# Second bound taken later, and a new order of the last projection rounds and the first ten exponential groups

## The chip, the cores and the metric

One Trainium2 chip, eight cores. Every core runs the same program on its own share of the work and none waits for another. The metric is device time in microseconds of the slowest core, lower is better. Each core has TensorE (PE, matrix products into PSUM), VectorE (DVE), ScalarE (ACT), GpSimd (POOL) and SyncE (SP, which issues the large transfers). PSUM has eight banks of 128 x 512 float32.

## The reference

One transformer layer on x of shape (2, 4096, 2048): attention with low-rank queries and keys, then a feed-forward layer with quantized weights and activations, each followed by a residual sum and a layer norm. The change touches the first part only:

```python
cq = layer_norm(x @ w_dq, gamma_q);  q = cq @ w_uq            # 16 heads, 96 + 32 (rope)
ckv_kr = x @ w_dkv                                            # 128 + 64 (rope)
ckv = layer_norm(ckv_kr[..., :128], gamma_kv); kv = ckv @ w_ukv
scores = einsum(q, k) / sqrt(128);  scores = where(causal, -inf, scores)
out = einsum(softmax(scores), v) @ w_o
x = layernorm(x + out);  x = layernorm(x + ffn(x))
```

The kernel does not take the row maximum of the scores. It subtracts a bound from them instead, the product of the largest norm of a query and the largest norm of a key, which the softmax divides out again. The bound is computed twice: once for the query rows of rounds 0 to 4, once for those of rounds 5 to 7.

## The kernel before

Each core owns every fourth query row of one sequence, 8 blocks (rounds) of 128 rows, and computes all 4096 keys for itself. Every engine has one queue that it works off in the order written; engines wait for each other by counting semaphores.

**The projection** has 8 rounds r of 512 tokens. `main(r, k)` on PE multiplies a quarter of x (a 1 MB piece, landed in one of five ring buffers and cast to bf16 by POOL, L498) with both down-projections. Then ACT takes squares for the norm (`squares`, L1528) and the reciprocal root (`rstd`, L1535 and L1537); DVE scales (`scaled`, giving z, L1115 and L1118) and rotates (`krope`); PE transposes (`turn`), multiplies up (`knope`, `uq_inner`, `uq_outer`), ACT and DVE copy (`keys` L1553, `queries` L1569, `qrope`), PE transposes the queries (`qturn`, L653), both copy them out (`qcopy`). For the bound, ACT (in rounds 6 and 7 partly POOL) squares keys and queries (`ksquare` L1562, `qsquare` L1548), PE sums the squares over the head into PSUM bank 7 (`norms(r)`: the keys of round r and the queries of round r-1, L668 and L671), and DVE takes the maximum (`nred`, L1159). These steps are woven over rounds by hand.

**The bound** b is made by `bound_of(b)` on DVE (L1168, L1169, L1171: maximum, copy, product into `rt`), `root(b)` on ACT (L1575, L1577), `bound_rows(b)` on DVE (L1176), `bound(b)` on PE (L684, spreads it over the partitions) and `bound_spread(b)` on DVE (L1183, into `negB`). The second one needs `norms(8)`, the query norms of round 7, so it can't be made before the projection is over.

**Attention** has 197 groups k, each of up to three 128 x 512 tiles of scores of one n (n = 4 x query block + key head, 32 of them). `scores(k)` on PE (L749, mask L752) fills PSUM, `exps(k)` on ACT (L1620) takes the exponential into one of three buffers `e`, `values(k)` on PE (L773) multiplies with z into the bank of n. After an n's last group, DVE copies that bank to `obe` (`unnormed(n)`, L1239). The first `values` of the next n waits for that copy, and `scores(10)` waits for `unnormed(3)`. Groups 0 to 9 are written out by hand among the last steps of the projection. From k = 8 on a loop does, on PE, `scores(k+2)`, one small job in bank 7, and `values(k)`; `scores(k+2)` waits for `exps(k)`. The small jobs are listed in a table `BANK7` by the function `bank7_turns`: `sums` (L801, row sums), `spread` (L812), `unit` (L787, a piece of w_uv times w_o), `norms(8)` as "qnorm" at k = 18 and `bound(1)` as "bound" at k = 23. Each waits for the reader of the job before. POOL casts the pieces of w_o (L549) for the units; its third and fourth cast wait for `norms(8)`.

After it come the output projection (L871), the first layer norm, and the feed-forward part (L925, L1012), in which PE is busy nearly all the time.

The diff touches the tables at L97 to L132, PE at L724 to L857, DVE at L1199 to L1292 and ACT at L1590 to L1640.

Of the kernel before, what the change touches and what calls it, by code (L numbers as in the profile page):

```python
# [90 lines left out]
PAIRS = attention_pairs()  # L91
# [4 lines left out]

EARLY = 2 * SPLIT  # L97
LOOP_AT = 8
QNORM_AT, BOUND_AT = 18, 23


def bank7_turns():
    turns, sum_at = {QNORM_AT: ("qnorm", 7), BOUND_AT: ("bound", 1)}, {}
    ends = {k: n for n, k in LAST_OF.items()}
    first, last = BOUND_AT + 5, len(PAIRS) - 3
    units, sums = 0, 0
    due = {k + 2: n for n, k in LAST_OF.items() if 4 <= n < 31}
    norms = [(what, n) for n in range(4) for what in ("sums", "spread")]
    for k in range(EARLY, len(PAIRS) + 4):
        if k in due:  # L110
            norms += [("sums", due[k]), ("spread", due[k])]
        goal = 64 * (k - first) / (last - first)
        seam = k - 1 in ends
        want = units < 64 and k >= first and units < goal + 2
        if k in turns:
            pass
        elif seam and want:
            turns[k] = ("unit", units)
        elif norms:
            turns[k] = norms.pop(0)  # L120
        elif want and (k - 1 not in turns or units < goal):
            turns[k] = ("unit", units)
        if turns.get(k, ("",))[0] == "unit":
            units += 1
        if k not in turns and k >= BOUND_AT - 4 and not seam and k not in ends and sums < 32 and 2 * sums < units + 6:
            sum_at[k] = sums
            sums += 1
    assert units == 64 and not norms, (units, norms)
    return turns, sum_at
# [44 lines left out]
def _write(c):  # L174
# [27 lines left out]
    with top:  # L202
# [211 lines left out]
        with nc.Block() as blk:  # L414
# [160 lines left out]
            def _(e):  # L575
# [147 lines left out]
                main(7, 3)  # L723
                uq_outer(6)  # L724
                bound(0)
                uq_inner(6)


                def scores(k):
# [86 lines left out]


                scores(0)
                norms(6)
                turn(7)  # L820
                qturn(6)
                scores(1)
                values(0)
                scores(2)
                knope(7)
                values(1)
# [10 lines left out]
                scores(7)  # L837
                qturn(7)
                scores(8)
                norms(7)  # L840
                scores(9)
                values(6)
                values(7)
                NP_ = len(PAIRS)
                for k in range(LOOP_AT, NP_):
# [210 lines left out]
            def _(v):  # L1056
# [64 lines left out]
                def zturned(r):  # L1121
                    v.wait_ge(pe1, c("pe1", "T", r))
                    if r:
                        v.wait_ge(pe1, c("pe1", "kn", r - 1))
                    done1(v.tensor_copy(zT[:], bankb(4)[:, 0:512]), "zT", r)
# [72 lines left out]
                    cqturned(r - 1)  # L1198
                krturned(4)  # L1199
                qrope(4)  # L1200
                scaled(5)
                krope(5)
                qcopy(4)
                zturned(5)
                nred(4)
                cqturned(5)
                krturned(5)
                qrope(5)
                scaled(6)
                krope(6)  # L1210
                qcopy(5)
                nred(5)
                zturned(6)
                bound_of(0)
                krturned(6)
                cqturned(6)
                bound_rows(0)
                bound_spread(0)
                qrope(6)
# [51 lines left out]
                unnormed(3)  # L1271
                o_at = {LAST_OF[n] + 1: n for n in range(4, 32)}
                for k in range(LOOP_AT, len(PAIRS) + 1):
                    if k == QNORM_AT + 2:
                        bound_of(1)
                    elif k == QNORM_AT + 4:
                        bound_rows(1)
                    if k in o_at:
                        unnormed(o_at[k])
                    what, n = BANK7.get(k, ("", 0))  # L1280
                    if what == "unit":
                        wunit(n)
                    elif what == "sums":
                        weigh(n)
                    elif what == "spread":
                        normed(n)
                    elif what == "qnorm":
                        nred(8)
                    elif what == "bound":
                        bound_spread(n)  # L1290
                    if k in SUM_AT:
                        wsums(SUM_AT[k])  # L1292
# [221 lines left out]
            def _(a):  # L1514
# [65 lines left out]
                for r in range(1, 6):  # L1580
                    if r >= 2:
                        queries(r - 2)
                    rstd(r - 1)
                    if r >= 2:
                        ksquare(r - 2)
                        qcopy(r - 2)
                        qsquare(r - 2)
                    keys(r - 1)
                    squares(r)
                rstd(5)  # L1590
                queries(4)
                ksquare(4)
                qcopy(4)
                qsquare(4)
                keys(5)
                squares(6)
                rstd(6)
                queries(5)
                ksquare(5)
                qcopy(5)  # L1600
                qsquare(5)
                root(0)
# [30 lines left out]
                exps(6)  # L1633
                exps(7)
                exps(8)
                qcopy(7)
                for k in range(9, len(PAIRS)):
                    exps(k)
                    if k == QNORM_AT + 2:
                        root(1)  # L1640


# [185 lines left out]
```

## Time and profile before

| | |
|---|---|
| median of 3 runs (lowest, highest) | 1016.1 us (1015.78, 1016.44) |
| the profiled execution | 1016.32 us |
| its span on the slowest core, core 0 | 1014.6 us |
| spans of the eight cores | 1009.2 to 1014.6 us |
| PE busy | 943.1 us (93%) |
| ACT busy | 495.4 us (49%) |
| DVE busy | 603.8 us (60%) |
| POOL busy | 282.0 us (28%) |

The busy share is a mean over stages. The profile's slices show that PE is busy for less than 90% in the first 150 us and for 90% or more in nearly all slices after that. The profiled execution's time is 1.7 us longer than the span, which is what lies around the program's first and last instruction. TensorE's granted clock is 1.00 at 2.4 GHz and 0.50 at 1.2 GHz; a value between is a mean over a stretch.

### The profile page before, as it was taken

How to read it: one execution, taken by the hardware profiler on the slowest of the kernel's cores; microseconds unless marked ns; L12 is line 12 of the kernel's file. 1: busy time of each engine (PE TensorE's matmuls, PEld its weight loads, DVE VectorE, ACT ScalarE, POOL GpSimd, SP SyncE). 2: the span in 40 equal slices, each digit the busy share in tenths (PEclk: the TensorE clock that was granted, in tenths of full speed). 3: DMA queues.
4: the chain of work that ended last, by engine and by line, in shares of the span. 5: the costliest groups of instructions: out<-in, count | busy, mean ns of one | idle time of the engine just before them, and what ended most of it. 6: DMA issues, size and time to landing. Idle time of an engine off the chain costs nothing.

```text
span 1014.6 us, 16430 instructions; the slowest of 8 cores (1009.2 to 1014.6 us)
## 1 busy us (share of the span) xinstructions
PE 943.1 (93%) x5296; PEld 475.7 (47%) x5376; DVE 603.8 (60%) x820; ACT 495.4 (49%) x561; POOL 282.0 (28%) x169
## 2 busy tenths in 40 slices
PE   1688888999999999999999999999999999999996
PEld 1566744444444444444444444444444444444444
DVE  4255654466766655238888855555568997633444
ACT  0277876899899999944351233334313650000001
POOL 3777553112212212000010222222233124322200
PEclk9899999999999999999999999999999999999998
DMA  9999925179999985558887558877738744644044
GB/s 285 340 339 329 339 96 166 34 217 308 324 296 336 335 266 180 155 177 279 277 275 278 188 186 290 273 263 264 261 142 256 241 166 128 204 166 167 1 167 166
DMA packets 32480, 232.36 MB, mean 229 GB/s; under 512 B 3600, under 2 KB 3728, under 8 KB 4496
## 3 DMA queue, kind: packets, MB, share of 16 engines
q1 hardware_dynamic: 30672, 220.82, 65.4%
q10 hardware_dynamic: 1584, 9.44, 2.6%
q0 software_dynamic: 144, 1.05, 0.3%
q8 instruction: 48, 0.79, 0.3%
q14 instruction: 32, 0.26, 0.1%
HBM read 218.71 MB, written 12.58 MB: 228 GB/s over the span
## 4 chain that ended last, share of the span: by engine, by line
PE 77%; DMA 8%; ACT 4%; DVE 4%; issue 4%; POOL 1%; SPq 0%; DVEq 0%; ACTq 0%; POOLq 0%
PE ps L925 19%; PE ps L1012 16%; PE ps L773 10%; PE ps L749 10%; PE ps L871 6%; PE ps L982 5%; DMA ring<-w_pc 5%; DMA ring<-x_pc 3%; PE ps L787 3%; PE ps L595 2%; ACT e L1620 2%; ACT kf L1553 1%; PE ps L671 1%; PE ps L1031 1%; PE ps L812 1%
## 5 line engine op out<-in xcount | busy, mean ns | idle before, releaser
L1620 ACT ACTIVATE e<-ps,negB 128x1536 bf16<-128x1536 f32 (+3 forms) x197 | 268.9, 1403 | 27.2 <-PE ps L752 13.8
L560 POOL TENSOR_SCALAR wq<-ring 128x2048 bf16<-128x2048 int32 x64 | 126.1, 1981 | 412.3 <-DVE ring L1318 201.9
L925 PE MATMUL ps<-xqA,wq 128*128 128x512 bf16 x1024 | 222.0, 379 | 1.1 <-ACT xqA L1654 1.1
L1012 PE MATMUL ps<-wq,hT 128*128 128x512 bf16 x721 | 158.2, 379 | 0.8
L925 PEld LDWEIGHTS ps<-xqA,wq 128*128 128x128 bf16 x1024 | 100.1, 98 | 121.2 <-issue 1.5
L749 PE MATMUL ps<-q,kf 128*128 128x512 bf16 (+3 forms) x568 | 150.0, 362 | 5.5 <-ACT e L1620 3.9
L773 PE MATMUL ps<-e,zt 128*128 128x512 bf16 (+3 forms) x554 | 142.8, 363 | 7.1 <-DVE obe L1239 2.1
L1012 PEld LDWEIGHTS ps<-wq,hT 128*128 128x128 bf16 x736 | 72.0, 98 | 86.8
L549 POOL CAST wob<-ring 128x2048 bf16<-128x2048 f32 x32 | 59.7, 1893 | 188.9 <-PE ps L787 183.7
L871 PE MATMUL ps<-wp,q 128*128 128x512 bf16 x500 | 111.2, 379 | 0.6
L1685 ACT ACTIVATE rl<-ps 128x512 f32<-128x512 f32 x64 | 38.2, 597 | 149.0 <-PE ps L925 132.9
L1386 DVE TENSOR_TENSOR hmx<-ps,hmx 128x512 f32<-128x512 f32 x62 | 42.8, 691 | 83.5 <-ACT rl L1685 83.4
L595 PE MATMUL ps<-wdkvb,xT 128*128 128x192 bf16 x512 | 57.4, 254 | 31.4 <-DVE wukb L1083 20.1
L749 PEld LDWEIGHTS ps<-q,kf 128*128 128x128 bf16 x576 | 55.2, 98 | 66.7 <-issue 20.6
L1728 ACT ACTIVATE mv<-mv,eps 128x1 f32<-128x1 f32 x8 | 2.4, 295 | 169.2 <-DVE mv L1503 169.2
L773 PEld LDWEIGHTS ps<-e,zt 128*128 128x128 bf16 x576 | 50.1, 98 | 59.1 <-issue 17.1
L871 PEld LDWEIGHTS ps<-wp,q 128*128 128x128 bf16 x512 | 49.7, 98 | 58.1
L498 POOL CAST xT<-ring 128x2048 bf16<-128x2048 f32 x32 | 63.4, 1981 | 40.0 <-DMA ring<-x_pc 38.1
L1262 DVE TENSOR_REDUCE wsum<-ring 128x1 f32<-128x2048 f32 x32 | 72.9, 2278 | 0.5 <-DMA ring<-w_pc 0.5
L1257 DVE CAST wp<-ps 128x512 bf16<-128x512 f32 x64 | 44.2, 691 | 37.7 <-PE ps L787 35.8
L1318 DVE TENSOR_SCALAR ring<-ring,rsdnv 128x2048 int32<-128x2048 f32 x32 | 52.1, 1637 | 16.1 <-DMA ring<-w_pc 16.1
L595 PEld LDWEIGHTS ps<-wdkvb,xT 128*128 128x128 bf16 x512 | 41.9, 101 | 37.4 <-issue 34.9
(173 smaller groups left out, 1016.5 us busy)
## 6 DMA issues: line engine op xcount, KB each, us to landing
ring<-w_pc SPq DMA_DIRECT2D x128, 1024.0 KB, 8.5
ring<-x_pc SPq DMA_DIRECT2D x32, 1024.0 KB, 13.8
ring<-wo_pc SPq DMA_DIRECT2D x32, 1024.0 KB, 9.4
out_own<-y SPq DMA_DIRECT2D x7, 1024.0 KB, 3.9
y<-x_own SPq DMA_DIRECT2D x5, 1024.0 KB, 11.0
y<-x_dram ACTq DMA_DIRECT2D x4, 1024.0 KB, 9.9
x_dram<-yt ACTq DMA_DIRECT2D x3, 1024.0 KB, 12.0
yt<-x_own SPq DMA_DIRECT2D x2, 1024.0 KB, 24.0
```

Source lines behind the costliest of these rows:

```text
L498: p.tensor_copy(xT[n % 6][:], ring[SLOT[("x", n)]][:]).then_inc(pool1, 1)
L549: p.tensor_copy(wob[n % 4][:], ring[SLOT[("wo", n)]][:]).then_inc(pool2, 1)
L560: p.tensor_scalar(wq[n % 8][:], ringi[SLOT[("wf", n)]][:], 1.0, -1.0, op0=ALU.min, op1=ALU.max).then_inc(pool4_, 1)
L595: i = e.matmul(ps[:, o_:o_ + 192], xT[n % 6][:, q_ * 512 + j * P:q_ * 512 + (j + 1) * P], wdkvb[:, dc * 192:(dc + 1) * 192], start=dc == 0 ...
L749: i = e.matmul(ps[:, at0 + o_:at0 + o_ + w], Kf[:, ko:ko + P], rhs, start=True, stop=not p_.diag)
L773: i = e.matmul(dst, zt[:, kt * P:(kt + 1) * P], E[k % 3][:, o_:o_ + w], start=p_.first and a == 0, stop=p_.last and a == len(p_.tiles) - 1)
L871: i = e.matmul(bank(k), Q4[t][:, h * P:(h + 1) * P], Wp[h][:, k * 512:(k + 1) * 512], start=h == 0, stop=h == H - 1)
L925: i = e.matmul(bank(bnk), wq[n % 8][:, k % 4 * 512 + b * P:k % 4 * 512 + (b + 1) * P], ap3(xqA, half * 4 * D + k * P, [[OWN * D, P], [D, 4 ...
L1012: i = e.matmul(bank(DOWN_BANK[oc][q]), hT[:, kb * 1024 + q * P:kb * 1024 + (q + 1) * P], wq[n % 8][:, k % 4 * 512:(k % 4 + 1) * 512], star ...
L1262: done2(v.tensor_reduce(wsum[:, k:k + 1], ring[SLOT[item]][:], axis=AX.X, op=ALU.add, apply_absolute_value=True), "ws", k)
L1318: done(v.tensor_scalar(ringi[s_][:], ring[s_][:], (rsupv if n < 32 else rsdnv)[:], None, op0=ALU.mult), "wint", n)
L1620: a.activation(E[k % 3][:, 0:p_.width], ps[:, at0:at0 + p_.width], AF.Exp, scale=CSC, bias=negB[:, p_.n:p_.n + 1]).then_inc(act2, 1)
```

## The change

No instruction is added or taken out. The same work stands in another order on PE, ACT, DVE and (by the shared table) in bank 7.

```diff
-QNORM_AT, BOUND_AT = 18, 23
+QNORM_AT, ROOT_AT, BOUND_AT = 18, 27, 32
+UNITS_AT = 28
@@ bank7_turns
-    first, last = BOUND_AT + 5, len(PAIRS) - 3
+    first, last = UNITS_AT, len(PAIRS) - 3
@@ PE
                 bound(0)
-                uq_inner(6)
...
                 scores(0)
+                uq_inner(6)
                 norms(6)
                 turn(7)
                 qturn(6)
+                values(0)
                 scores(1)
-                values(0)
...
                 scores(8)
+                values(6)
+                scores(9)
                 norms(7)
-                scores(9)
-                values(6)
                 values(7)
@@ DVE (round 6; the same two swaps in round 5)
-                scaled(6)
                 krope(6)
+                scaled(6)
                 qcopy(5)
                 nred(5)
                 zturned(6)
                 bound_of(0)
+                cqturned(6)
                 krturned(6)
-                cqturned(6)
@@ DVE, loop
-                    if k == QNORM_AT + 2:
+                    if k == ROOT_AT - 4:
                         bound_of(1)
-                    elif k == QNORM_AT + 4:
+                    elif k == ROOT_AT + 3:
                         bound_rows(1)
@@ ACT
+                queries(4)
                 rstd(5)
-                queries(4)
...
-                rstd(6)
                 queries(5)
                 ksquare(5)
+                rstd(6)
                 qcopy(5)
...
                 exps(8)
+                exps(9)
                 qcopy(7)
-                for k in range(9, len(PAIRS)):
+                for k in range(10, len(PAIRS)):
                     exps(k)
-                    if k == QNORM_AT + 2:
+                    if k == ROOT_AT:
                         root(1)
```

In the table of bank 7, `bound(1)` leaves k = 23 for k = 32, and the `sums` and `spread` that stood between move up by one place each; the units stay where they were. The stream of transfers keeps its order.

ACT in round 6, before (`sqA` are the squares, `rsA` the reciprocal root, `qtok` the copied queries):

```order
L1528 ACTIVATE sqA,ssq<-ps 128x128 x5
L1535 ACTIVATE rsA<-ssq,eps 128x5
L1537 ACTIVATE rsA<-rsA 128x5
L1569 ACTIVATE qtok<-ps 128x16x32 x3
L1562 ACTIVATE ksq<-kf 128x2048
L1541 ACTIVATE q_5_48<-ps 128x1024
```

and now:

```order
L1529 ACTIVATE sqA,ssq<-ps 128x128 x5
L1570 ACTIVATE qtok<-ps 128x16x32 x3
L1563 ACTIVATE ksq<-kf 128x2048
L1536 ACTIVATE rsA<-ssq,eps 128x5
L1538 ACTIVATE rsA<-rsA 128x5
L1542 ACTIVATE q_5_48<-ps 128x1024
```

The reciprocal root went behind the copies of the queries and the squares of the keys.

ACT around the second root, before: it stands behind the exponentials of group 20, ahead of those of group 21 (1280 wide, the first of n = 8).

```order
L1620 ACTIVATE e_61<-ps,negB 128x1024
L1575 ACTIVATE rt<-rt 4x3
L1577 ACTIVATE rt<-rt 4x3
L1620 ACTIVATE e_59<-ps,negB 128x1280
L1620 ACTIVATE e_60<-ps,negB 128x1536
L1620 ACTIVATE e_61<-ps,negB 128x1536
```

and now it stands behind those of group 27:

```order
L1621 ACTIVATE e_61<-ps,negB 128x1024
L1621 ACTIVATE e_59<-ps,negB 128x1280
L1621 ACTIVATE e_60<-ps,negB 128x1536
L1621 ACTIVATE e_61<-ps,negB 128x1536
L1621 ACTIVATE e_59<-ps,negB 128x1024
L1621 ACTIVATE e_60<-ps,negB 128x1280
L1621 ACTIVATE e_61<-ps,negB 128x1536
L1621 ACTIVATE e_59<-ps,negB 128x1536
L1576 ACTIVATE rt<-rt 4x3
L1578 ACTIVATE rt<-rt 4x3
L1621 ACTIVATE e_60<-ps,negB 128x1024
```

Seven groups of exponentials moved ahead of the root.

PE at `norms(7)`, before (after `scores(8)`; `ksq`, `qsq` are the norms' inputs, `e,zt` is `values`, `q,kf` is `scores`):

```order
L668 MATMUL ps<-ksq,constb 128x512
L671 MATMUL ps<-qsq,constb 128x512
...
L749 MATMUL ps<-q_1_44,kf 128x256
L752 MATMUL ps<-constb 128x4x32
L749 MATMUL ps<-q_1_44,kf 128x128
L752 MATMUL ps<-constb 128x128
L773 MATMUL ps<-e_59,zt 128x512
L773 MATMUL ps<-e_59,zt 128x4x96
L773 MATMUL ps<-e_60,zt 128x4x64
L773 MATMUL ps<-e_60,zt 128x4x32
```

and now:

```order
L773 MATMUL ps<-e_59,zt 128x512
L773 MATMUL ps<-e_59,zt 128x4x96
L749 MATMUL ps<-q_1_44,kf 128x256
L752 MATMUL ps<-constb 128x4x32
L749 MATMUL ps<-q_1_44,kf 128x128
L752 MATMUL ps<-constb 128x128
L669 MATMUL ps<-ksq,constb 128x512
L672 MATMUL ps<-qsq,constb 128x512
...
L773 MATMUL ps<-e_60,zt 128x4x64
L773 MATMUL ps<-e_60,zt 128x4x32
```

`norms(7)` moved behind `values(6)` and `scores(9)`, next to `values(7)`.

## Rows read from the trace of the kernel before

**Rows 1.** PE's waits, 100 to 200 us: who waited for whom, us, times, longest.

```profile
PE ps L749 <- ACT e L1620: 3.5, 3, 2.7
```

**Rows 2.** Timeline of core 0: start, us, engine, line, operation [idle before <- releaser].

```profile
121.92 0.22 DVE L1171 TENSOR_SCALAR rt<-qm,kmx 4x5 f32<-4x5 f32 x1
...
162.77 3.73 POOL L549 CAST wob<-ring 128x2048 bf16<-128x2048 f32 x2 [5.16 <-PE ps L671]
...
164.85 1.67 DVE L1171 TENSOR_SCALAR rt<-qm,kmx 4x3 f32<-4x3 f32 x1
...
166.61 0.20 ACT L1575 ACTIVATE rt<-rt 4x3 f32<-4x3 f32 x1 [3.90 <-DVE rt L1171]
...
168.63 0.81 PE L749 MATMUL ps<-q,kf 128*128 128x512 bf16 x3 [2.66 <-ACT e L1620]
```

**Rows 3.** Timeline of core 0, PE: first tile of groups 21 and 25.

```profile
163.02 0.38 PE L749 MATMUL ps<-q,kf 128*128 128x512 bf16 x1
...
172.96 0.50 PE L749 MATMUL ps<-q,kf 128*128 128x512 bf16 x1
```

**Rows 4.** Timeline of core 2, PE: first tile of groups 21, 25, 29 and 33.

```profile
163.21 0.38 PE L749 MATMUL ps<-q,kf 128*128 128x512 bf16 x1
...
171.69 0.38 PE L749 MATMUL ps<-q,kf 128*128 128x512 bf16 x1
...
178.04 0.38 PE L749 MATMUL ps<-q,kf 128*128 128x512 bf16 x1
...
184.13 0.38 PE L749 MATMUL ps<-q,kf 128*128 128x512 bf16 x1
```

**Rows 5.** Busy time by stretch, core 0: PE, PEld, DVE, ACT, POOL, then clock, DMA.

```profile
130.00:135.00 5.00, 4.88 (x40) 2.81 (x38) 2.53 (x7) 2.39 (x4) 0.00 (x0) 0.78 0.81 282
...
170.00:175.00 5.00, 5.00 (x26) 2.70 (x25) 0.91 (x3) 3.19 (x3) 0.00 (x0) 0.68 0.73 205
```

**Rows 6.** The same view of core 2.

```profile
170.00:175.00 5.00, 5.00 (x36) 2.66 (x35) 1.29 (x5) 4.28 (x5) 0.00 (x0) 1.00 0.63 198
```

**Rows 7.** The same view of core 1.

```profile
130.00:135.00 5.00, 4.65 (x43) 2.82 (x42) 3.78 (x8) 3.56 (x6) 0.55 (x1) 1.00 0.93 314
```

**Rows 8.** Timeline of core 0, ACT in round 6.

```profile
114.11 0.30 ACT L1535 ACTIVATE rsA<-ssq,eps 128x5 f32<-128x5 f32 x1
...
114.64 1.57 ACT L1569 ACTIVATE qtok<-ps 128x512 bf16<-128x512 f32 x3
...
116.09 1.92 ACT L1562 ACTIVATE ksq<-kf 128x2048 bf16<-128x2048 bf16 x1
```

**Rows 9.** Timeline of core 0: PE from `qturn(5)` on, and POOL's last cast of x.

```profile
116.80 1.06 PE L653 MATMUL ps<-constb,qtok 128*128 128x128 bf16 x16
...
118.48 0.38 PE L671 MATMUL ps<-qsq,constb 128*128 128x512 bf16 x1 [0.62 <-ACT ksq L1562]
...
119.09 1.89 POOL L498 CAST xT<-ring 128x2048 bf16<-128x2048 f32 x1 [1.50 <-DMA ring<-x_pc]
```

**Rows 10.** Timeline of core 0, PE at `norms(6)` and `qturn(6)`.

```profile
128.48 0.38 PE L668 MATMUL ps<-ksq,constb 128*128 128x512 bf16 x1 [2.25 <-ACT rsA L1535]
...
132.56 1.07 PE L653 MATMUL ps<-constb,qtok 128*128 128x128 bf16 x16
```

**Rows 11.** Timeline of core 1, the same two.

```profile
129.16 0.38 PE L668 MATMUL ps<-ksq,constb 128*128 128x512 bf16 x1 [2.25 <-ACT rsA L1535]
...
131.99 1.07 PE L653 MATMUL ps<-constb,qtok 128*128 128x128 bf16 x16
```

**Rows 12.** Timeline of core 0 around `unnormed(3)` and `scores(10)`.

```profile
145.22 0.68 DVE L1159 TENSOR_REDUCE km<-ps 36x1 f32<-36x512 f32 x1 [1.53 <-PE ps L671]
...
146.04 0.69 DVE L1239 CAST obe<-ps 128x512 bf16<-128x512 f32 x1
...
146.88 0.59 PE L749 MATMUL ps<-q,kf 128*128 128x512 bf16 x2 [0.94 <-DVE obe L1239]
```

**Rows 13.** Spans and mean granted clock by core.

```profile
core 0: 1014.6 us, clock 0.991
...
core 2: 1012.9 us, clock 0.991
```

More of the change, by code:

```diff
@@ L124, in bank7_turns @@
             units += 1
-        if k not in turns and k >= BOUND_AT - 4 and not seam and k not in ends and sums < 32 and 2 * sums < units + 6:
+        if k not in turns and k >= UNITS_AT - 9 and not seam and k not in ends and sums < 32 and 2 * sums < units + 6:
             sum_at[k] = sums
@@ L1200, in _ @@
                 qrope(4)
+                krope(5)
                 scaled(5)
-                krope(5)
                 qcopy(4)
                 zturned(5)
+                cqturned(5)
                 nred(4)
-                cqturned(5)
                 krturned(5)
                 qrope(5)
+                krope(6)
                 scaled(6)
-                krope(6)
                 qcopy(5)
```

## The prediction, on record before the changed kernel ran

> **What bounds the kernel now.** I read the slices of the page first: PE is nearly always busy after 150 us, so an order change before that can only win PE's waits there, and what it wins must then be carried by PE to the end. I did not find a later stretch in which anything but PE's own work would swallow it. Next I read PE's waits between 100 and 200 us. The largest is a wait of PE for an exponential [rows 1]; its longest piece, 2.66 us, lies at 168.63 us, ahead of `scores(23)` [rows 2]. The timeline shows the chain behind it. ACT stood 3.90 us in `root(1)` because DVE's product `rt` of 4 x 3 elements took 1.67 us, where the same product of the first bound took 0.22 us. It ended at 164.85 + 1.67 = 166.52 us, just when POOL's two casts ended (162.77 + 3.73 = 166.50 us). The exponentials of group 21 are queued behind the root, and PE's `scores(23)` waits for them. Second comes a wait of 2.25 us ahead of `norms(6)` [rows 10]: PE waits there for ACT, which is behind with the squares.
>
> Then I read the stretches of 5 us with the granted clock. After the 2.66 us wait core 0 has a mean clock of 0.68 between 170 and 175 us [rows 5], so PE ran part of it at 1.2 GHz, and core 2, after the same wait, has 1.00 [rows 6]. After the 2.25 us wait core 0 has 0.78 between 130 and 135 us [rows 5] and core 1 has 1.00 [rows 7]. So each of the two waits costs twice on some cores: once as a wait, once as slow matmuls behind it.
>
> **The second bound, and the clock behind it.** From the first tile of group 21 (n = 8) to that of group 25, core 0 needs 172.96 - 163.02 = 9.94 us [rows 3]. Core 2, at full clock, needs 171.69 - 163.21 = 8.48 us. The next two n have groups of the same shapes, and there core 2 needs 178.04 - 171.69 = 6.35 us and 184.13 - 178.04 = 6.09 us [rows 4]. With the root gone from n = 8, it should look like them. Taking the shorter, the wait is worth 8.48 - 6.09 = 2.4 us; by the longer it is 2.1, and the wait itself, 2.66 us, is the upper bound. The low clock is worth 9.94 - 8.48 = 1.5 us, on those cores that have it. ACT doesn't take the wait's place: its three exponentials of a diagonal group and its followers stay below PE's work, or PE could not have kept 6.09 us.
>
> Where the root's work goes: `bound_of(1)` (three small DVE instructions) moves from k = 20 to k = 23, after POOL's two casts, so its product should take 0.22 us again. The third and fourth cast of w_o follow `norms(8)`, whose place (k = 18) is unchanged, and the next cast waits for unit 3 at k = 37. The root's two activations of 0.20 us come four groups later than the product, so ACT should not wait for DVE. They lie now between exponentials of groups 27 and 28. That costs ACT 0.4 us and PE between 0 and 0.4 us; I take 0, since a 1024-wide group follows, the shortest. On PE, `bound(1)` and the `spread` that it displaces change places, which is 0. `negB` is first needed at group 85. Should POOL hold up the product again at its new place, 3.7 us of casts (the length of the two) would still fit in the four groups between, some 6 us.
>
> The Trainium skill, "SBUF — State Buffer", section "Who interferes with whom", says that a VectorE operation in a two-port mode, such as tensor_scalar, and a GpSimd operation take the same port pair for their whole length, and whoever comes second blocks. By that rule 166.52 beside 166.50 us is no accident. It would make the stall at the old place certain as long as the casts are there, and leave the sum as it is, since no cast stands at the new place. By another reading (a late semaphore, say) the product would be slow again, and the same four groups would hide it.
>
> **Rounds 5 and 6.** In round 6 the reciprocal root ran at 114.11 us and the copies of the queries started at 114.64 us [rows 8]. Behind them come the squares of the keys, for which PE waited 0.62 us at `norms(5)` [rows 9]. With the root moved behind, copies and squares start 0.5 us earlier, and `norms(5)`, `turn(6)`, `knope(6)` and `main(7, 3)` follow. No more than 0.62 us can be had there, since `qturn(5)` ends only then. The last piece of x is cast by 119.09 + 1.89 = 120.98 us [rows 9], and PE can't be at `main(7, 3)` by then: `norms(5)` starts at 118.0 us at best and takes eight matmuls of 0.22 us, and `turn(6)`, `main(7, 2)` and `knope(6)` stand between. So DMA does not stop it. Against it: z(6) now comes after root and DVE's scaling, and `turn(6)` waits for it. The root takes 0.5 us [rows 8] and I estimate DVE's two products at 1 us, together 1.5 us after the squares, while `norms(5)` starts 0.5 us after them (they end at 116.09 + 1.92 = 118.01 us, it starts at 118.48 us) and takes 1.8 us, so z(6) should be ready 0.8 us ahead. I take -0.5 us, with bounds -0.6 and +0.3. The swaps of round 5 exchange two neighbours on ACT, the sum of which `norms(4)` waits for before and after: 0. `uq_inner(6)` behind `scores(0)` opens a gap of some 0.4 us before `scores(0)`, for `negB`, but the time is taken from the 2.25 us wait: 0. `values(0)` ahead of `scores(1)` fills a wait for DVE: 0 to -0.2 us, I take 0, since ACT's copy (1.02 us) is in the way of group 1 anyway.
>
> Whether the 1.2 GHz stretch before `qturn(6)` stays is open. From `norms(6)` to `qturn(6)` core 0 needs 132.56 - 128.48 = 4.1 us [rows 10], core 1 at full clock 131.99 - 129.16 = 2.8 us [rows 11]: 1.25 us. The idle time is nearly as long as before, only in two pieces of about 0.4 and 1.7 us. I take it that the slowest core still has it.
>
> **Group 9 and norms(7).** `norms(7)` moves behind `values(6)` and `scores(9)`. A matmul of 512 columns costs PE 0.22 us (two take 0.59, three 0.81 us [rows 12, 2]). These two jobs have 896 and 640 columns, so 0.65 us. On DVE, `nred(7)` started at 145.22 us and `unnormed(3)` at 146.04 us, when `values(7)` had ended, and `scores(10)` waited 0.94 us for it [rows 12]. Now `nred(7)` starts at 145.87 us and takes 0.68 us, less what the two overlap, so `unnormed(3)` starts near 146.5 us: +0.45 us, on PE's path. Bounds: 0 and +0.7. The earlier exponentials of group 9 don't help, since group 10 waits for the same copy.
>
> **The sum.** Against the profiled execution, 1016.32 us (span 1014.6 us [rows 13]): -2.4 (wait) - 1.5 (clock behind it) - 0.5 (round 6) + 0.45 (norms(7)) = -3.95, which gives 1012.4 us. The profiled execution is 0.2 us above the median of the runs, so 1012.2 us beside the median of 1016.1 us. Core 2 has no low clock to lose at 170 us [rows 6]: 1012.9 - 2.4 - 0.5 + 0.45 = 1010.45 us of span, and with the 1.7 us around it 1012.2 us. Two cores arrive at the same time, so the forecast does not hang on core 0. What a measurement of this kernel tells from no change is about 0.2%, 2 us.
>
> **Rivals.**
> 1. The low clock ahead of `qturn(6)` goes too. For it: core 1 shows that a wait of 2.25 us need not bring it, and the pieces are shorter now. Against it: the idle sum is the same, and it must go on all slow cores. It gives 1012.2 - 1.25 = 1011.0 us.
> 2. Only part of n = 8's gain: something late takes the root's place, most likely the first `values` of n = 8, which waits for `unnormed(7)` on DVE, or the rounds give nothing. If the late one keeps 1.4 us of the 2.4: 1012.2 + 1.4 = 1013.6 us. For it: DVE's queue at that point is full of small jobs. Against it: n = 9 and n = 10 have the same queue and need 6.35 and 6.09 us.
> 3. No gain: ACT waits for the product at k = 27 as it did at k = 20 (another releaser than POOL). Wait and clock stay, the terms -0.5 and +0.45 cancel: 1016.1 us. Against it: four groups of slack, more than the whole 3.90 us.
> 4. Slower: PE loses its clock in the first groups of the loop. The place is `scores(10)`, where the wait grows from 0.94 to 1.4 us. From there to group 21 PE is the bound for 16 us. Each us of it at 1.2 GHz costs about 0.5 us, so it outweighs the gain of 3.9 us from 8 us on, and 14 us at 1.2 GHz give 1012.2 + 7 = 1019 us. The low stretches that the rows show are far shorter: 0.68 over 5 us is 3.2 us.
>
> **Chances.** Forecast 0.50, rival 1 0.22, rival 2 0.17, rival 3 0.07, rival 4 0.04. Faster by over 0.2% means below 1014.1 us: the forecast, rival 1 and most of rival 2, 0.87; within 0.2%: 0.09; slower 0.04. The forecast's own range is 1011.4 to 1013.0 us. With rival 1's lower bounds (another 0.3 on the wait, 0.2 on the round, 0.45 on norms(7)) the range begins at 1010.0 us, and it ends at 1014.2 us with rival 2.
>
> **What would show it.** Right: ACT's `root(1)` with no wait of note and a product `rt` near 0.22 us; 6.1 to 6.4 us from group 21 to 25 and a clock of 1.00 from 165 to 175 us on all cores; `norms(5)` 0.5 us earlier; `unnormed(3)` started right behind `nred(7)`, without a gap. Wrong: a product again over 1 us, PE waiting over 1 us between groups 20 and 30, a clock below 0.9 after 140 us, or a gain that is in the trace at 200 us and gone at the end.

## The result: 1011.7 us, and where the time went

The changed kernel takes 1011.74 us (median of 6 runs, 1010.95 to 1012.88) beside 1015.94 us for the kernel before on the same chip (6 runs, 1014.79 to 1017.11). The ratio is 0.9958, 95% interval 0.9947 to 0.9969. In some executions one die of the chip runs at a lower granted clock than the other; ratios leave these runs out and medians keep them, so the two can part by some tenths of a us. The profiled execution took 1010.98 us. The busy times on its page, and the spans of two cores:

```profile
PE 947.7 (94%) x5376; PEld 475.5 (47%) x5376; DVE 601.5 (60%) x820; ACT 495.5 (49%) x561; POOL 280.1 (28%) x169
```

```profile
core 0: 1009.0 us, clock 0.994
...
core 2: 1009.2 us, clock 0.995
```

The page is that of core 2; PE is busy for 94% of it, 93% before (on core 0). PE's waits between 100 and 200 us, on core 2 (who waited for whom, us, times, longest):

```profile
PE ps L669 <- ACT rsA L1536: 1.8, 1, 1.8
PE ps L749 <- DVE obe L1240: 1.4, 1, 1.4
...
PE ps L749 <- ACT e L1621: 0.8, 2, 0.5
```

PE's wait for the exponentials was 3.5 us with a longest of 2.7 us before [rows 1]. Now it is 0.8 us with a longest of 0.5 us. The largest wait that is left is the one ahead of `norms(6)`. Behind it comes the wait for `obe`, which was 0.94 us [rows 12] and is 1.4 us.

The timeline of core 0 of the changed kernel, first the part from `qturn(5)` to `qturn(6)` (start, us, engine, line, operation, idle before and releaser):

```profile
115.88 1.06 PE L654 MATMUL ps<-constb,qtok 128*128 128x128 bf16 x16
...
116.99 0.38 PE L672 MATMUL ps<-qsq,constb 128*128 128x512 bf16 x1
...
117.39 0.28 DVE L1119 TENSOR_TENSOR cqb<-ps,rsA 128x128 bf16<-128x128 f32 x1
...
118.50 0.39 PE L611 MATMUL ps<-constb,zt 128*128 128x128 bf16 x4
...
119.05 1.89 POOL L499 CAST xT<-ring 128x2048 bf16<-128x2048 f32 x1 [1.76 <-DMA ring<-x_pc]
...
119.99 0.14 DVE L1169 TENSOR_REDUCE kmx<-km 4x1 f32<-4x5 f32 x1
120.17 0.96 DVE L1170 COPY qm<-km 4x5 f32<-4x5 f32 x1
...
121.54 0.21 ACT L1576 ACTIVATE rt<-rt 4x5 f32<-4x5 f32 x1 [0.87 <-DVE rt L1172]
...
121.95 2.04 ACT L1554 ACTIVATE kf<-ps 64x1024 bf16<-64x1024 f32 x2
...
127.47 0.58 PE L669 MATMUL ps<-ksq,constb 128*128 128x512 bf16 x1 [1.83 <-ACT rsA L1536]
...
131.22 1.07 PE L654 MATMUL ps<-constb,qtok 128*128 128x128 bf16 x16
```

and then `norms(7)` to the first tile of group 29:

```profile
144.32 0.68 DVE L1160 TENSOR_REDUCE km<-ps 36x1 f32<-36x512 f32 x1 [2.18 <-PE ps L672]
...
144.93 0.67 DVE L1240 CAST obe<-ps 128x512 bf16<-128x512 f32 x1
...
145.75 0.59 PE L749 MATMUL ps<-q,kf 128*128 128x512 bf16 x2 [1.37 <-DVE obe L1240]
...
161.64 3.73 POOL L550 CAST wob<-ring 128x2048 bf16<-128x2048 f32 x2 [5.12 <-PE ps L672]
...
161.88 0.38 PE L749 MATMUL ps<-q,kf 128*128 128x512 bf16 x1
...
167.86 0.38 PE L749 MATMUL ps<-q,kf 128*128 128x512 bf16 x1
...
168.59 0.22 DVE L1172 TENSOR_SCALAR rt<-qm,kmx 4x3 f32<-4x3 f32 x1
...
173.38 0.19 ACT L1576 ACTIVATE rt<-rt 4x3 f32<-4x3 f32 x1
...
174.05 0.38 PE L749 MATMUL ps<-q,kf 128*128 128x512 bf16 x1
```

The product `rt` takes 0.22 us, 3.2 us after the casts' end (161.64 + 3.73 = 165.37 us), and ACT's root has no wait. From group 21 to group 25 it is 167.86 - 161.88 = 5.98 us where it was 9.94 us [rows 3]. Core 2, the same two tiles and one more:

```profile
162.80 0.38 PE L749 MATMUL ps<-q,kf 128*128 128x512 bf16 x1
...
168.78 0.38 PE L749 MATMUL ps<-q,kf 128*128 128x512 bf16 x1
...
181.22 0.38 PE L749 MATMUL ps<-q,kf 128*128 128x512 bf16 x1
```

The first two are 5.98 us apart too, where core 2 had 8.48 us [rows 4]. The third is the first tile of group 33. The root's two activations now lie between groups 25 and 33, and PE takes 181.22 - 168.78 = 12.44 us from one to the other, as it did before without them (184.13 - 171.69 us [rows 4]).

The stretches of core 0 with the granted clock (the column of 0.98 and 1.00):

```profile
130.00:135.00 5.00, 4.67 (x48) 3.19 (x48) 3.60 (x6) 2.73 (x5) 1.33 (x1) 0.98 0.61 221
170.00:175.00 5.00, 4.60 (x39) 2.56 (x38) 2.13 (x4) 4.57 (x6) 0.00 (x0) 1.00 0.43 129
```

Behind group 21 the clock is 1.00 instead of 0.68 [rows 5]. The same holds between 160 and 180 us on all eight cores; before, six of the eight had 0.91 there. The 0.98 is not a cure: the slow stretch of this core has only moved ahead of 130 us, into `norms(6)`, whose first matmul above takes 0.58 us instead of 0.38 us.

Cut at marks that both timelines have, core 0 reads:

| stretch of core 0, us | before | after | difference |
|---|---|---|---|
| start to `qturn(5)` | 116.80 | 115.88 | -0.92 |
| `qturn(5)` to `norms(6)` | 11.68 | 11.59 | -0.09 |
| `norms(6)` to `qturn(6)` | 4.08 | 3.75 | -0.33 |
| `qturn(6)` to group 21 | 30.46 | 30.66 | +0.20 |
| group 21 to group 25 | 9.94 | 5.98 | -3.96 |
| group 25 to the end | 841.6 | 841.1 | -0.5 |
| span | 1014.6 | 1009.0 | -5.6 |

The first and the last row can't be put down to the change. `qturn(5)` starts between 115.5 and 117.7 us on the cores before and between 115.5 and 116.6 us now, as the pieces of x land; whether the swaps of round 5 have a part in it, no run here shows. Behind group 25 the eight cores took 838.5 to 841.6 us before and 838.5 to 841.1 us now. So 4.0 of the 5.6 us lie where the second bound stood. The rounds and the first groups together are worth 0.2 us on this core, in one profiled execution each.

### The profile page after: what moved, and what is told of

It is laid out like the page before. It is cut to its first block, busy times and chain, and to the rows that moved or that the text cites. A ratio compares the mean times of both kernels' runs of the same rounds, so it can differ in the third digit from the quotient of the medians.

```text
span 1009.2 us, 16510 instructions; the slowest of 8 cores (1005.7 to 1009.2 us)
## 1 busy us (share of the span) xinstructions
PE 947.7 (94%) x5376; PEld 475.5 (47%) x5376; DVE 601.5 (60%) x820; ACT 495.5 (49%) x561; POOL 280.1 (28%) x169
## 4 chain that ended last, share of the span: by engine, by line
PE 76%; DMA 11%; DVE 5%; issue 3%; ACT 3%; POOL 1%; SPq 0%; DVEq 0%; ACTq 0%; POOLq 0%
PE ps L926 19%; PE ps L1013 16%; PE ps L773 11%; PE ps L749 10%; DMA ring<-x_pc 8%; PE ps L872 6%; PE ps L983 5%; DMA ring<-w_pc 3%; PE ps L787 3%; ACT e L1621 1%; POOL xT L499 1%; PE ps L596 1%; PE ps L1032 1%; PE ps L812 1%; PE ps L752 1%
## 5 line engine op out<-in xcount | busy, mean ns | idle before, releaser
L749 PE MATMUL ps<-q,kf 128*128 128x512 bf16 (+2 forms) x576 | 151.1, 361 | 3.0 <-DVE obe L1240 1.4
L773 PE MATMUL ps<-e,zt 128*128 128x512 bf16 (+2 forms) x576 | 146.1, 361 | 5.3 <-DVE obl L1240 1.7
L499 POOL CAST xT<-ring 128x2048 bf16<-128x2048 f32 x32 | 61.3, 1914 | 42.6 <-DMA ring<-x_pc 38.5
## 6 DMA issues: line engine op xcount, KB each, us to landing
y<-x_own SPq DMA_DIRECT2D x5, 1024.0 KB, 10.7
```

Of the source, the lines that this page charges most:

```text
L499: p.tensor_copy(xT[n % 6][:], ring[SLOT[("x", n)]][:]).then_inc(pool1, 1)
L749: i = e.matmul(ps[:, at0 + o_:at0 + o_ + w], Kf[:, ko:ko + P], rhs, start=True, stop=not p_.diag)
L773: i = e.matmul(dst, zt[:, kt * P:(kt + 1) * P], E[k % 3][:, o_:o_ + w], start=p_.first and a == 0, stop=p_.last and a == len(p_.tiles) - 1)
```

## The experiments

Each ran with the kernel before on the same chip. They form three sets of four, in the order of the table, on three chips (before: 1016.08, 1019.42 and 1018.88 us), so the ratios are what compares. Theory A: DVE's small product was held until POOL's casts ended. PE's wait and the slow clock behind it follow from that, and the rest of the change is worth about nothing. The rivals: the root's own work, or the bound's place in DVE's queue, was the cost, whatever POOL does; or the new order of the rounds and groups carries part of the gain.

| kernel | median, us | ratio, 95% interval |
|---|---|---|
| second bound moved alone | 1011.73 | 0.9955 (0.9941 to 0.9968) |
| order changed alone | 1015.60 | 0.9992 (0.9983 to 1.0001) |
| before, casts held back | 1012.87 | 0.9963 (0.9950 to 0.9975) |
| before, product one group earlier | 1015.08 | 0.9988 (0.9979 to 0.9997) |
| changed, `norms(7)` back | 1014.58 | 0.9955 (0.9942 to 0.9968) |
| before, casts held and product earlier | 1015.74 | 0.9966 (0.9954 to 0.9978) |
| changed, `norms(7)` last | 1014.46 | 0.9953 (0.9940 to 0.9966) |
| changed, key squares first | 1016.06 | 0.9968 (0.9957 to 0.9980) |
| changed, again | 1014.42 | 0.9956 (0.9944 to 0.9968) |
| changed, `norms(7)` last, again | 1014.56 | 0.9948 (0.9933 to 0.9963) |
| the same, rounds 5 and 6 as before | 1015.09 | 0.9958 (0.9943 to 0.9973) |
| second bound alone, again | 1014.69 | 0.9962 (0.9950 to 0.9974) |

**The second bound moved alone.** The kernel before with the tables and the places of `bound_of(1)`, `root(1)`, `bound_rows(1)` and `bound(1)` of the changed one:

```diff
-QNORM_AT, BOUND_AT = 18, 23
+QNORM_AT, ROOT_AT, BOUND_AT = 18, 27, 32
+UNITS_AT = 28
```

> The kernel before with the second bound alone moved as in the change (table of bank 7, bound_of at k = 23, root after group 27, bound_rows at k = 30); all other orders as before. My theory: this part carries the whole gain, so n = 8 takes 6.0 to 6.2 us at full clock (before: 8.48 us, and 9.94 us where PE's clock fell), the product rt takes 0.22 us, and the time is 3.9 us under before on a core that had the low clock behind the wait, 2.5 us on one that had not: about 1012.1 us against 1015.9 us. The rival (the rounds carry a good part, since norms(6) starts 0.8 us earlier on the mean over the cores in the changed kernel) expects about 1013.5 us here.

It has the whole gain, 0.9955 beside 0.9958. The product takes 0.22 us and the clock is 1.00 between 160 and 180 us on all cores, while PE waits 0.94 us ahead of `scores(10)` and 2.25 us ahead of `norms(6)`, as before. Group 21 to group 25 takes 5.97 or 5.98 us on every core.

**The order changed alone**, the changed kernel with these tables and places put back.

> The changed kernel with the second bound put back to its old place; the new order of the rounds and of groups 0 to 9 stays. My theory: the rounds give 0.5 to 0.8 us and norms(7) behind scores(9) takes 0.4 us back, so 0.1 to 0.4 us under before, not to be told from it, with PE waiting 2.7 us again ahead of scores(23). The rival (the rounds matter) expects 1.5 to 2.5 us under before.

1015.60 us: at most 0.2% is in the new order, and the interval takes in no change. The timeline of core 0 shows the product and PE's wait as they were, 1.67 and 2.67 us:

```profile
163.09 1.67 DVE L1171 TENSOR_SCALAR rt<-qm,kmx 4x3 f32<-4x3 f32 x1
...
166.88 1.12 PE L748 MATMUL ps<-q,kf 128*128 128x512 bf16 x3 [2.67 <-ACT e L1620]
```

**Casts held back.** The kernel before, every engine in its old order; POOL's third cast of w_o also waits for the product.

```diff
                     elif n == 2:
                         p.wait_ge(pe1, c("pe1", "norms", NCH))
+                        p.wait_ge(dve1, c("dve1", "kq2", 1))
```

> The kernel before with one wait more on POOL: its third cast of w_o waits for the second bound's product on DVE. Root and bound stay at their old places. Theory A (POOL's cast held the product up): the product takes about 0.2 us and ends near 165.1 us on core 0's clock of before, ACT's wait falls from 3.9 to about 2.4 us, PE's wait ahead of scores(23) from 2.66 to about 1.2 us, so 1.4 us faster, and up to 2.9 us where the low clock goes too. Rival B (the product is slow by itself, or waits for something on DVE): still about 1.67 us, no change of the time. Theory A leaves 1.2 us of the wait, which is the place in DVE's queue behind weigh(4).

Core 0; the first and the last row are the first tiles of groups 21 and 25:

```profile
161.05 0.38 PE L750 MATMUL ps<-q,kf 128*128 128x512 bf16 x1
...
162.88 0.22 DVE L1172 TENSOR_SCALAR rt<-qm,kmx 4x3 f32<-4x3 f32 x1
...
163.19 0.20 ACT L1576 ACTIVATE rt<-rt 4x3 f32<-4x3 f32 x1 [2.44 <-DVE rt L1172]
163.23 3.73 POOL L550 CAST wob<-ring 128x2048 bf16<-128x2048 f32 x2 [7.56 <-DVE rt L1172]
...
165.21 0.81 PE L750 MATMUL ps<-q,kf 128*128 128x512 bf16 x3 [1.20 <-ACT e L1621]
...
166.47 0.51 DVE L1177 TENSOR_TENSOR ex<-rt,constb 4x12 f32<-4x12 f32 x1
...
168.07 0.38 PE L750 MATMUL ps<-q,kf 128*128 128x512 bf16 x1
```

This is the run that decides. Nothing but the time of two casts was changed, and the same product at the same place takes 0.22 us. So the casts held it. But they were not the whole cost: ACT still waits 2.44 us for the product, and PE 1.20 us instead of 2.66 us. Group 21 to group 25 takes 168.07 - 161.05 = 7.02 us instead of 8.48 us. Behind that shorter wait no core lost its clock. So 1.46 us of wait and 1.5 us of slow clock should be saved, 3.0 us; the medians say 3.2 us. The new neighbour of the casts is held in its turn: `ex` took 0.15 us in the changed kernel and takes 0.51 us here, from 166.47 to 166.98 us, where the casts end at 166.96 us.

**Product one group earlier.** The kernel before with `bound_of(1)` at `QNORM_AT + 1`.

```diff
-                    if k == QNORM_AT + 2:
+                    if k == QNORM_AT + 1:
                         bound_of(1)
```

> The kernel before with bound_of(1) one step earlier on DVE, right behind nred(8) and ahead of weigh(4); root and bound at their old places. If POOL's two casts hold the product up, it starts near 164.0 us and still ends with them near 166.5 us, now 2.5 us long; weigh(4) behind it and PE's spread(4) come 2 us late, scores(23) no earlier, and the time stays within 0.5 us of before. If the place in the queue behind weigh(4) made the wait, the product ends at 164.2 us, ACT waits 1.5 us instead of 3.9 us, and the kernel is 2.3 to 3.8 us faster.

```profile
161.21 3.73 POOL L549 CAST wob<-ring 128x2048 bf16<-128x2048 f32 x2 [5.15 <-PE ps L671]
...
161.96 0.15 DVE L1168 TENSOR_REDUCE kmx<-km 4x1 f32<-4x8 f32 x1
162.14 0.98 DVE L1169 COPY qm<-km 4x3 f32<-4x3 f32 x1
163.23 1.73 DVE L1171 TENSOR_SCALAR rt<-qm,kmx 4x3 f32<-4x3 f32 x1
164.87 0.16 DVE L1247 RECIPROCAL rec<-ps 128x4 bf16<-128x4 f32 x1
...
165.05 0.20 ACT L1575 ACTIVATE rt<-rt 4x3 f32<-4x3 f32 x1 [3.90 <-DVE rt L1171]
165.29 0.38 PE L812 MATMUL ps<-constb,rec 128*128 128x128 bf16 x4 [1.54 <-DVE rec L1247]
...
167.07 1.25 PE L749 MATMUL ps<-q,kf 128*128 128x512 bf16 x3 [0.96 <-ACT e L1620]
```

Both casts are one row here. Half of 3.73 us is a single one, so the first ends near 163.1 us and the second at 164.94 us. The copy ends at 162.14 + 0.98 = 163.12 us, the product at 163.23 + 1.73 = 164.96 us: each let go with the end of a cast. Earlier by a group is therefore no help to PE's wait, since the casts wait for the same `norms(8)` and begin before DVE gets there. The wait only splits, 1.54 + 0.96 = 2.50 us, because `rec` now stands behind the product. Group 21 to group 25 still takes 8.47 or 8.48 us on the cores at full clock. Behind the split wait the clock fell on three of eight cores, not on six; on this one, `scores(23)` takes 1.25 us instead of 0.81 us. That may be the 0.1% by which the ratio lies below 1, which isn't shown.

The Trainium skill, "SBUF — State Buffer", section "Who interferes with whom", has DVE copies and tensor_scalar in a two-port mode contend with GpSimd, tensor_tensor with both inputs in SBUF with a GpSimd instruction that reads SBUF, and tensor_reduce on this chip never. These rows agree in every case: copy 0.98 us and product 1.73 us, `ex` 0.51 us, and the reduction in the middle of a cast its usual 0.15 us.

**Both together**, the two edits above in one kernel.

> The kernel before with both small edits: POOL's third cast waits for the second bound's product, and bound_of(1) runs right behind nred(8). Root and bound stay at their old places. If the wait had two parts, the held-up product (1.45 us, seen in the run with the later cast) and the place behind weigh(4) in DVE's queue (the 1.20 us left there), PE's wait ahead of scores(23) falls to 0.3 to 0.5 us, which is the root itself (two activations of 0.2 us and their gaps), and the time to 1012.0 us, what the move of the whole bound reached. A rival (weigh(4), now behind three more instructions, makes spread(4) late) expects a new wait of 0.3 to 0.6 us on PE there and 1012.5 us.

```profile
163.09 0.38 PE L750 MATMUL ps<-q,kf 128*128 128x512 bf16 x1
...
164.35 0.20 ACT L1576 ACTIVATE rt<-rt 4x3 f32<-4x3 f32 x1 [1.57 <-DVE rt L1172]
...
166.37 0.81 PE L750 MATMUL ps<-q,kf 128*128 128x512 bf16 x3 [0.33 <-ACT e L1621]
...
169.23 0.38 PE L750 MATMUL ps<-q,kf 128*128 128x512 bf16 x1
```

With the casts out of the way the earlier product does count: ACT's wait is 1.57 us and PE's 0.33 us, and group 21 to group 25 takes 169.23 - 163.09 = 6.14 us. Two lines get 0.9966, close to the whole change.

This parts the cost of the old place, at full clock. From 8.48 to 7.02 us, 1.46 us, is the hold by the casts. From 7.02 to 6.14 us, 0.88 us, is the place in DVE's queue behind `weigh(4)`, which makes the reciprocal `rec`. From 6.14 to 5.98 us, 0.16 us, is the rest, with the root still ahead of the exponentials of group 21. The rival that the place itself costs something is true for 1.04 of the 2.50 us.

**`norms(7)` back to its old place** in the changed kernel.

```diff
                 scores(8)
+                norms(7)
+                scores(9)
                 values(6)
-                scores(9)
-                norms(7)
                 values(7)
```

> The changed kernel with norms(7) put back ahead of scores(9) and values(6), its place before. My theory of the prediction: nred(7) starts 0.65 us earlier against qturn(7), unnormed(3) 0.45 us earlier, PE's wait ahead of scores(10) falls from 1.37 to 0.94 us and the time by 0.45 us, to 1011.3 us. The rival (the new order lets ACT run exps(9) earlier and wins that back) expects no change or up to 0.3 us slower.

PE's wait ahead of `scores(10)` is 0.94 us again. Of the 0.45 us that I expected, 0.42 us are there between two marks: `qturn(6)` to the first matmul of `norms(8)` takes 28.85 us, 29.27 us in the changed kernel (medians of the eight cores). The time is not told apart from that of the changed kernel.

**`norms(7)` last**, behind `values(7)`, and on DVE `unnormed(3)` ahead of `nred(7)`, run twice.

```diff
                 scores(9)
-                norms(7)
                 values(7)
+                norms(7)
@@ DVE
-                nred(7)
                 unnormed(3)
+                nred(7)
```

> The changed kernel with norms(7) behind values(7) on PE and nred(7) behind unnormed(3) on DVE. If the order norms(7), values(7), unnormed(3) makes the wait ahead of scores(10), then unnormed(3) now starts when values(7) is done, 1.7 us earlier on PE, the eight matmuls of norms(7) cover it, and the wait of 1.37 us falls to 0 to 0.2 us: 1.1 to 1.4 us faster than the changed kernel, 1010.5 us. The rival (group 10 then waits for group 8's exponential on ACT, or POOL's squares for norms(7) come late) expects a wait of 0.5 us or more left there.

> The changed kernel with norms(7) behind values(7), and nred(7) behind unnormed(3) on DVE. Theory A (what PE waits ahead of scores(10) is lost for good): 1.4 us less than the changed kernel beside it, ratio to the kernel before near 0.9945. Theory B (what is won there is given back later, or drowned by what the start does): within 0.5 us of the changed kernel.

Two rows of core 2 in the second run, `norms(6)` and the first tile of group 21, and the same two of core 1 of the changed kernel; both cores are at full clock there:

```profile
128.97 0.38 PE L669 MATMUL ps<-ksq,constb 128*128 128x512 bf16 x1 [1.84 <-ACT rsA L1536]
...
160.92 0.38 PE L749 MATMUL ps<-q,kf 128*128 128x512 bf16 x1
```

```profile
127.69 0.38 PE L669 MATMUL ps<-ksq,constb 128*128 128x512 bf16 x1 [1.83 <-ACT rsA L1536]
...
161.32 0.38 PE L749 MATMUL ps<-q,kf 128*128 128x512 bf16 x1
```

The stretch is 31.95 us instead of 33.63 us, and the wait ahead of `scores(10)` is gone. Of these 1.7 us, 1.5 us belong to the edit: `qturn(6)` to `norms(8)` takes 27.74 us instead of 29.27 us (medians of the eight cores, in both runs of this order). From `norms(6)` to `qturn(6)`, which it does not touch, cores at full clock differ by up to 0.2 us. From `norms(6)` to the end the quickest core needs 1005.6 - 128.97 = 876.6 us in both runs of this order, and 878.1 us in the changed kernel again (core 3: 1006.3 - 128.21 us). The times don't show it. The ratios 0.9953 and 0.9948 lie below 0.9956 by less than half an interval. The metric is the slowest core, and which one that is depends on scatter as large as the gain: the slowest core of the second run, core 5, was at `qturn(5)` only at 120.28 us, its quickest at 117.54 us, and behind group 25 it took 842.1 us where core 1 took 838.6 us. It is likely the best order of those tried, but that isn't shown in the metric.

**The changed kernel again, rounds 5 and 6 back, the bound alone again**, the base and two neighbours of the run above.

> The changed kernel once more, as the base for the three that follow on the same chip. Expected ratio to the kernel before: 0.9958, as measured, that is some 4.2 us less; PE waits 1.37 us ahead of scores(10).

> The same with rounds 5 and 6 (the swaps on ACT and DVE, uq_inner(6), values(0) and scores(1)) in the order of the kernel before; second bound and groups 6 to 9 stay. If the round part is worth what the start of norms(6) showed (0.5 to 0.8 us): 0.5 to 0.8 us above the kernel with norms(7) last. If that part is worth nothing: equal to it within 0.3 us. The wait ahead of norms(6) goes back to 2.25 us in both cases.

> The kernel before with the second bound alone moved, once more. Theory A (the bound carries the gain; rounds -0.5 and norms(7) +0.43 cancel): within 0.3 us of the changed kernel, ratio near 0.9957. Theory B (one of the two other parts is worth more than the other): 0.5 us or more to one side of it.

With the second run of `norms(7)` last, these are four kernels on one chip with ratios within 0.14% of each other and overlapping intervals. The part of rounds 5 and 6 and the place of `norms(7)` can't be told from nothing by time. `qturn(5)` to `norms(6)` says the same, as a mean over the eight cores: 11.3 us in the changed kernel again and 11.2 us with the bound alone; 11.3 us with `norms(7)` last and 11.5 us when the rounds go back. The first set reads differently: there it is 11.35 us with the order alone, and 11.7 to 11.9 us in the three kernels with the old rounds. In that set x landed earlier (`qturn(5)` at 115.2 to 117.4 us, here at 117.0 to 120.7 us). So the new rounds can win 0.4 to 0.6 us of this stretch, and in other traces they win 0.1 us or nothing. That the landing of x decides it fits these traces, but isn't shown.

**Squares of the keys ahead of those of x.** On ACT, `ksquare(6)` before `squares(7)`.

```diff
                 keys(6)
+                ksquare(6)
                 squares(7)
...
-                ksquare(6)
```

> The changed kernel with ACT's squares of the keys of round 6 ahead of squares(7). norms(6) waits for the former, z(7) for the latter. Theory: norms(6) starts 1.3 us earlier, PE's idle piece ahead of it falls from 1.8 to 0.5 us, and the clock stays at 1.00 from 125 to 135 us on all eight cores; z(7) comes 0.4 us later and then holds turn(7), so cores at full clock gain nothing or lose up to 0.4 us and those with the low clock gain 0.8 to 1.2 us: 1010.8 us. Rival: the low clock comes all the same, since the idle time now stands ahead of turn(7); then 1011.7 us or slower.

```profile
128.46 0.38 PE L669 MATMUL ps<-ksq,constb 128*128 128x512 bf16 x1 [1.48 <-ACT sqA L1529]
...
129.03 0.49 DVE L1100 TENSOR_TENSOR kt<-ps,rot 128x128 f32<-128x128 f32 x2 [0.93 <-ACT sqA L1529]
...
131.30 0.28 DVE L1119 TENSOR_TENSOR cqb<-ps,rsA 128x128 bf16<-128x128 f32 x1
...
132.10 0.38 PE L611 MATMUL ps<-constb,zt 128*128 128x128 bf16 x4 [1.75 <-DVE cqb L1119]
```

This was meant to take the largest wait that is left. It turned one wait into two: 1.48 us ahead of `norms(6)`, and 1.75 us ahead of `turn(7)`, since DVE's rotation and the scaling come behind the squares that now are late. The kernel's median is 1.5 us above those of the two variants of the changed kernel on the same chip, 1014.58 and 1014.46 us, with intervals that just overlap. My reading, that ACT's order of two jobs was the cause of the wait, was wrong; ACT has too much to do between `keys(6)` and `turn(7)`, and what comes first only decides who waits.

## Why the prediction was right where it was, and what missed

The forecast was 1012.2 us and the measured median is 1011.74 us. That lies in the stated range and in the forecast's own, 1011.4 to 1013.0 us; the chance given to a faster kernel was 0.87. Step by step:

- **The wait at the second bound, -2.4 us.** Right in size: on core 2 group 21 to 25 took 8.48 us [rows 4] and now takes 5.98 us, 2.5 us less and a little under the 6.1 to 6.4 us that I gave as the sign. ACT has no wait at the root, and its two activations between the exponentials cost PE nothing (12.44 us from group 25 to 33 both times). The cause was only half told. That POOL's casts held the product was an inference from 166.52 beside 166.50 us, and the casts held back show it. But I put ACT's whole wait of 3.90 us down to the slow product. The hold was worth 1.46 us of it. Another 0.87 us (2.44 to 1.57 us) was the product's place behind `weigh(4)`, which I had not named. The size came right all the same, since it was read from the neighbours n = 9 and n = 10 and not from the hold.
- **The clock behind it, -1.5 us.** Right: 9.94 to 5.98 us on core 0 is 2.5 + 1.5 us, and no core is slow there any more.
- **Round 6, -0.5 us.** This step failed as a term of the sum: 0.1 us was left of it. Its first half came as worked out: `norms(5)` followed `qturn(5)` by 1.11 us instead of 1.68 us on core 0, and z(6) was ready at 117.67 us for a `turn(6)` at 118.50 us, 0.8 us ahead as estimated. But I let the gain run on to the end, and most of it was given back 3 us later.

  From `norms(5)` to `norms(6)` (from its first query matmul to the first key matmul) the kernel before needs 10.0 us on every core. The changed one needs 10.0 to 10.7 us. What comes between is the first bound: arriving earlier, its copy `qm` falls under POOL's last cast of x and takes 0.96 us (the cast ends at 120.94 us, the copy at 121.13 us), where it took 0.16 us on most cores before. ACT's `root(0)` waits 0.87 us for it, and `keys(6)` and all that `norms(6)` needs follow. On core 3, where the copy took 1.21 us, 0.7 us went. Over the eight cores the loss is the copy's time less 0.5 us (1.21 and 0.73 us, 1.14 and 0.65 us, 0.96 and 0.48 us, 0.74 and 0.26 us, 0.64 and 0.17 us), and nothing where the copy took 0.16 or 0.30 us. Counted from `qturn(5)`, the mean over the cores is -0.40 us at `norms(5)` and -0.09 us at `norms(6)`.

  It is the very mechanism that I had named for the second bound, and I didn't look for it at the first, though [rows 9] have the cast up to 120.98 us and [rows 2] the first bound's product at 121.92 us: 0.9 us behind it, with the copy in between. With `qturn(5)` also 0.92 us earlier on this core and the last piece of x no earlier (cast at 119.05 and 119.09 us), they had to meet. How much is lost differs by core and run, with when the last cast of x runs. With the order alone, in the first set, it was 0.37 us on one core and 0.17 us or nothing on the others. In the last set the stretch from `norms(5)` to `norms(6)` was 10.0 to 10.6 us in the changed kernel, and the bound alone, with the old order, had up to 10.1 us.
- **`norms(7)`, +0.45 us.** Right in size at its place: 1.37 - 0.94 = +0.43 us. But `qturn(6)` to group 21 grew by only 0.20 us (core 1, at full clock both times: by 0.22 us). The other 0.2 us came ahead of `scores(10)`, between `qturn(6)` and the tail of round 7. There the prediction had one edit with bounds 0 to -0.2 us, `values(0)` ahead of `scores(1)`, and took 0. Two pairs of runs speak for the lower bound, though none had that edit alone. From `qturn(6)` to `norms(8)` the kernel before takes 29.06 us, and the changed one with `norms(7)` back takes 28.85 us. With `norms(7)` last it is 27.74 us, and 27.95 us where the rounds, and with them `values(0)`, go back. So `norms(7)` costs 0.42 us, and the new place of `values(0)` gives 0.2 us.
- **The sum.** -4.0 - 0.1 + 0.2 = -3.9 us by the marks, -3.95 us forecast, -4.2 us by the medians. The round term and the values term missed against each other, by 0.4 and 0.2 us, below what the metric tells. That the sum lies this close is in part luck.
- **Rival 1**, the low clock ahead of `qturn(6)` gone: no. The mean clock between 120 and 140 us is 0.91 on cores 0, 2, 4 and 5, before and after. **Rivals 2 to 4**: nothing in groups 21 to 25 comes late, and no core loses its clock in the first groups.

## What to carry to other kernels

Look for a small instruction that ends together with another engine's long one, and read the end times, not the durations. Then move one of the two and see whether the small one shrinks, and how much of the wait goes with it: here 1.46 of 2.66 us. A step that makes an engine arrive earlier must be followed to the next point that has such a neighbour, since what is won can be lost there. And when the metric is the slowest of eight cores, compare stretches between marks on cores in the same clock: 1.5 us is plain there and lost in the times.

## What the runs showed of the hardware that I had not expected

- A product of twelve numbers is held for as long as POOL casts, 1.67 and 1.73 us instead of 0.22 us, and so are a copy (0.96, 0.98 and 1.21 us instead of 0.16 us) and a small tensor_tensor (0.51 us instead of 0.15 us). A reduction of the same kind of rows is not (0.15 us). With the product on the path to ACT, the hold made 1.46 of the 2.66 us that PE waited.
- Between the same two marks, cores at full clock agree within 0.02 us from group 21 to group 25: 5.97 or 5.98 us on all cores of the nine traces with the bound moved, 8.47 or 8.48 us wherever the hold stands. Behind group 25 the cores of one trace spread by up to 5.5 us (838.5 to 844.0 us in the changed kernel again). That is more than the 1.5 us of `norms(7)` last; its cause stays open.
- Whether the clock falls after a wait of about 2 us differs by core and run of one kernel. Behind the wait ahead of `norms(6)`, 1.5 to 2.25 us, it fell on 47 of the 112 cores of the 14 traces. Behind the 2.66 us ahead of `scores(23)` it fell on 12 of 16 (kernel before and order alone), behind 1.54 and 0.96 us on 3 of 8, behind 1.20 us on none of 8. One such fall costs 1.3 to 1.5 us; on one core (core 2 of the changed kernel again, clock 0.83 between 120 and 140 us, elsewhere 0.91) some 2.5 us. What decides between two cores with the same wait stays open.
